# Expert layers of an eight-layer network: rows and gate logits from one product, centred gate tables, and the best two experts by maximum and comparison

### Which function is being tuned?

```python
def _ln_t(v, eps=1e-05):
    m = jnp.mean(v, axis=-1, keepdims=True)
    s = jnp.var(v, axis=-1, keepdims=True)
    return (v - m) / jnp.sqrt(s + eps)
...
# layer 1 (8 experts; the shares are the softmax over all eight)
logits = jnp.einsum('bsd,ed->bse', x, gate_w)
probs = jax.nn.softmax(logits, axis=-1)
topk_probs, topk_idx = jax.lax.top_k(probs, TOP_K)
...
# layers 4 and 5 (8 experts; shares scaled to a sum of one)
rw, sel = jax.lax.top_k(probs, TOP_K)
rw = rw / jnp.sum(rw, axis=-1, keepdims=True)
...
# layer 7 (16 experts; rows are queries, shares are sigmoids)
router_logits = x.reshape(T, Edim) @ w_router.T
gate_logits, assign = jax.lax.top_k(router_logits, TOP_K)
q = (x.reshape(T, Edim) @ w_mh.T).reshape(T, H, D)
...
gates = jax.nn.sigmoid(gate_logits)
```

### What was edited?

The tables of gates and of queries are centred (their mean over the channels is subtracted) once, in layer 1, and no longer corrected with column sums. The gate table of the layer is copied beside the identity matrix, so that one product of a tile with both gives the transposed half and the logits. The best two experts come from a maximum, a comparison and a tie-break, for all sixteen tiles at once, in place of MAX8 and an index search for each tile. The Exp and the shares move behind the expert table. In layer 7 the rows need no correction on VectorE, and each unit is stored when it is ready; the count products of every layer now wait for the last rows too.

```diff
--- before.py
+++ after.py
@@ Core.__init__
-        self.ident, self.mean_m, self.ones, self.ltri = (small.take(P) for _ in range(4))
+        self.gate_last = small.take(MOST)
+        self.ident = small.take(P)
+        self.gate_first = small.take(MOST)
+        self.mean_m, self.ones, self.ltri = (small.take(P) for _ in range(3))
@@ layer_experts: sync
-            if memory:
-                sp.wait_ge(moved.sem, moved(1))
-            else:
-                sp.wait_ge(rows_ready.sem, rows_ready(u + 1))
+            sp.wait_ge(rows_ready.sem, rows_ready(u + 1))
@@ gpsimd, at its start
+        if layer != 1:
+            nc.gpsimd.tensor_copy(k.gate_first[:, 0:n], gate_w[:, 0, :])
+            nc.gpsimd.tensor_copy(k.gate_last[:, MOST - n:], gate_w[:, 1, :])
+            pool.drain().then_inc(gates_ready.sem, 1)
@@ row_psum
+        return k.PS[:, u % 2 * 4 + tt, 0:2 * piece].rearrange("p (t n) -> p t n", t=CT)[:, :, 0:P]
+    def query_psum(u, tt):
         return k.PS[:, u % 2 * 2 + tt // 2, tt % 2 * CH:(tt % 2 + 1) * CH]
@@ tensor
-        for ct in range(CT):
-            mm = nc.tensor.matmul(bank(7)[:, 0:n], k.ones, gate_w[:, ct, :], start=ct == 0, stop=ct == CT - 1)
-        if memory:
-            for ct in range(CT):
-                mm = nc.tensor.matmul(bank(5)[:, 0:CH], k.ones, k.mh_w[:, ct, :], start=ct == 0, stop=ct == CT - 1)
-        mm.then_inc(sums_psum.sem, 1)
+        if layer == 1:
+            for i, table in enumerate([*k.gates, k.mh_w]):
+                out = bank(i // 4 + 6)[:, i % 4 * MOST:i % 4 * MOST + table.shape[-1]]
+                for ct in range(CT):
+                    mm = nc.tensor.matmul(out, k.mean_m, table[:, ct, :], start=ct == 0, stop=ct == CT - 1)
+            mm.then_inc(sums_psum.sem, 1)
+        gate_and_unit = k.WS[:, 0:2 * MOST + P]
+        pe.wait_ge(gates_ready.sem, gates_ready(1))
         for u in range(UNITS):
...
             for tt in range(TT):
-                for ct in range(CT):
-                    nc.tensor.transpose(row_psum(u, tt)[:, ct * P:(ct + 1) * P], k.X[:, ct, u * UNIT + tt * P:u * UNIT + (tt + 1) * P], ident)
-            for tt in range(TT):
                 t = u * TT + tt
-                x = k.X[:, :, t * P:(t + 1) * P]
-                for ct in range(CT):
-                    mm = nc.tensor.matmul(bank(6)[:, t * n:(t + 1) * n], x[:, ct], gate_w[:, ct, :], start=ct == 0, stop=ct == CT - 1)
+                out = bank(u % 2 * 4 + tt)
+                nc.tensor.matmul(out[:, 0:piece], k.X[:, 0, t * P:(t + 1) * P], gate_and_unit[:, MOST:MOST + piece], start=True, stop=False, skip_group_check=True)
+                mm = nc.tensor.matmul(out[:, P:P + piece], k.X[:, 1, t * P:(t + 1) * P], gate_and_unit[:, MOST - n:MOST + P], start=False, stop=True, skip_group_check=True)
             mm.then_inc(rows_psum.sem, 1)
...
+        pe.wait_ge(rows_ready.sem, rows_ready(UNITS))
         pe.wait_ge(mask_ready.sem, mask_ready(1))
@@ vector
-        V.tensor_copy(gate_sum, bank(7)[:, 0:n])
-        if memory:
-            V.tensor_copy(query_sum, bank(5)[:, 0:CH])
+        if layer == 1:
+            dve.wait_ge(sums_psum.sem, sums_psum(1))
+            for i, table in enumerate([*k.gates, k.mh_w]):
+                mean = bank(i // 4 + 6)[:, i % 4 * MOST:i % 4 * MOST + table.shape[-1]]
+                V.tensor_tensor(table, table, spread(mean, 1, CT), ALU.subtract)
...
+            dve.drain().then_inc(gates_ready.sem, 1)
...
+                V.tensor_copy(probs[:, bass.ds(u * TT, TT), :], k.PS[:, s * 4:s * 4 + TT, P:P + n])
                 dve.drain().then_inc(stats_ready.sem, 1)
...
-        V.tensor_tensor(probs, logits, spread(rstd, 2, n), ALU.mult)
-        V.tensor_tensor(prod, spread(gate_sum, 1, TILES), spread(shift, 2, n), ALU.mult)
...
-        for t in range(TILES):
-            V.max(top[:, t, :], probs[:, t, :])
-        dve.drain()
-        for t in range(TILES):
-            V.max_index(k.IDX[:, t, :], top[:, t, :], probs[:, t, :])
...
+        V.tensor_scalar(backwards, k.iota[:, 0:n], -1.0, float(n), ALU.mult, ALU.add)
+        V.tensor_tensor(probs, probs, spread(rstd, 2, n), ALU.mult)
+        dve.drain()
+        values = probs
+        for c, top in enumerate((best, second)):
+            V.tensor_reduce(top, values, AX.X, ALU.max)
+            dve.drain()
+            V.tensor_tensor(own[c], values, spread(top, 2, n), ALU.is_equal)
+            dve.drain()
+            V.tensor_tensor(own[c], own[c], spread(backwards, 1, TILES), ALU.mult)
+            dve.drain()
+            V.tensor_reduce(red, own[c], AX.X, ALU.max)
+            dve.drain()
+            V.tensor_tensor(own[c], spread(backwards, 1, TILES), spread(red, 2, n), ALU.is_equal)
+            dve.drain()
+            if c == 0:
+                V.scalar_tensor_tensor(prod, own0, -1e30, probs, ALU.mult, ALU.add)
+                dve.drain()
+                values = prod
         V.tensor_tensor(mask, own0, own1, ALU.add).then_inc(mask_ready.sem, 1)
+        V.tensor_tensor(expo, second, best, ALU.subtract)
+        if layer == 1:
+            V.tensor_tensor(lifted, probs, spread(best, 2, n), ALU.subtract)
+        if memory:
+            V.tensor_copy(share[:, :, 0], best)
+            V.tensor_copy(share[:, :, 1], second)
...
-            for t in range(TILES):
-                V.scalar_tensor_tensor(rows[:, t, :], query_sum, shift[:, t:t + 1], rows[:, t, :], ALU.mult, ALU.add)
-            dve.drain().then_inc(moved.sem, 1)
+        dve.drain().then_inc(shifted.sem, 1)
...
+        if not memory:
+            dve.wait_ge(probs_ready.sem, probs_ready(1))
+            if layer == 1:
+                V.tensor_reduce(total, lifted, AX.X, ALU.add)
+            else:
+                V.tensor_scalar(total, expo, 1.0, None, ALU.add)
+            dve.drain()
+            V.reciprocal(share[:, :, 0], total)
+            dve.drain()
+            V.tensor_tensor(share[:, :, 1], share[:, :, 0], expo, ALU.mult)
@@ scalar
+        elif layer == 1:
+            nc.scalar.activation(expo, expo, ACT.Exp)
+            nc.scalar.activation(lifted, lifted, ACT.Exp).then_inc(probs_ready.sem, 1)
         else:
-            nc.scalar.activation(probs, probs, ACT.Exp).then_inc(probs_ready.sem, 1)
+            nc.scalar.activation(expo, expo, ACT.Exp).then_inc(probs_ready.sem, 1)
```

More of the change, by code:

```diff
@@ L120, in __init__ @@
         self.XU = self.SQ[1]
-        self.WS = sb("WS", P, 9344)
-        self.IDX = sb("IDX", P, TILES, 8, dtype=U32)
+        self.WS = sb("WS", P, 9376)
+        self.IDX = sb("IDX", P, TT, 8, dtype=U32)
         self.PLACE = sb("PLACE", P, TILES * 4, dtype=I32)
@@ L127, in __init__ @@
         self.PS = ctx.enter_context(nc.psum_tensor("PS", [P, 8, 512], F32))
-        small = Carver(self.WS, 0, 9344)
-        self.ident, self.mean_m, self.ones, self.ltri = (small.take(P) for _ in range(4))
+        small = Carver(self.WS, 0, 9376)
+        self.gate_last = small.take(MOST)
+        self.ident = small.take(P)
+        self.gate_first = small.take(MOST)
+        self.mean_m, self.ones, self.ltri = (small.take(P) for _ in range(3))
         self.iota = small.take(PIX)
@@ L670, in layer_experts @@
     rstd, shift = keep.take(TILES), keep.take(TILES)
-    gate_sum, counts, n_chunks, ends, first = (keep.take(n) for _ in range(5))
+    backwards, n_chunks, ends, first = (keep.take(n) for _ in range(4))
+    total, expo = keep.take(TILES), keep.take(TILES)
+    lifted = keep.take(TILES, n) if layer == 1 else None
     chunk_of = keep.take(TILES * 2)
@@ L676, in layer_experts @@
     ahead = at_places.take(chunks)
-    red, top = keep.take(TILES), keep.take(TILES, 8)
+    red, best, second = (keep.take(TILES) for _ in range(3))
     probs, pos, prod = (keep.take(TILES, n) for _ in range(3))
@@ L686, in layer_experts @@
     tile_counts, running = keep.take(n, TILES), keep.take(n, TILES)
-    resets = probs.rearrange("p t n -> p (t n)")
-    query_sum = tile_counts.rearrange("p n t -> p (n t)")
+    resets = pos.rearrange("p t n -> p (t n)")
+    piece = P + n
     xc = [at_work.take(CH) for _ in range(DEPTH)]
@@ L695, in layer_experts @@
     mix_t = [at_end.take(CT, UNIT) for _ in range(2)]
+    gates_ready = Count(k, "gates_ready", 1)
     rows_psum, stats_ready, std_ready, shift_ready, rows_ready = (
         Count(k, name, UNITS) for name in ("rows_psum", "stats_ready", "std_ready", "shift_ready", "rows_ready"))
-    sums_psum, probs_ready, mask_ready, count_ready, tokens_psum, table_ready = (
-        Count(k, name, 1) for name in ("sums_psum", "probs_ready", "mask_ready", "count_ready", "tokens_psum", "table_ready"))
+    sums_psum = Count(k, "sums_psum", 1) if layer == 1 else None
+    probs_ready, mask_ready, count_ready, tokens_psum, table_ready = (
+        Count(k, name, 1) for name in ("probs_ready", "mask_ready", "count_ready", "tokens_psum", "table_ready"))
     one_hot_ready = Count(k, "one_hot_ready", PARTS)
@@ L705, in layer_experts @@
```

(52 more changed lines are left out.)

### What did one profiled run look like?

How to read it: one execution, slowest core, us unless ns; L and a number is a source line. 1 busy time by engine, 2 the same in 40 slices (tenths; PEclk the granted TensorE clock), 3 DMA queues, 4 the chain that set the end, 5 groups by cost and what they waited for, 6 DMA issues and landing times.

```text
span 2095.3 us, 21760 instructions
## 1 busy us (share of the span) xinstructions
PE 1584.9 (76%) x6178; PEld 1052.4 (50%) x6179; DVE 1007.1 (48%) x1867; ACT 698.8 (33%) x1220; POOL 328.0 (16%) x384
## 2 busy tenths in 40 slices
PE   5877549999995788766677664896489964776894
PEld 2554445767673545433334224464457742365782
DVE  3233352222224546439999995444533343255552
ACT  2233322333333464243433412232223323112442
POOL 0000002222211000000000000463044400004660
PEclk9877559999997799877878876898589977867997
DMA  8000051110102000123333325124411120111223
GB/s 287 1 0 0 9 192 36 33 35 31 35 20 88 0 0 1 78 94 101 102 118 94 111 70 201 63 86 128 161 58 63 61 95 27 28 40 59 89 82 128
DMA packets 91429, 152.07 MB, mean 73 GB/s; under 512 B 22701, under 2 KB 70510, under 8 KB 90222
## 3 DMA queue, kind: packets, MB, share of 16 engines
q1 hardware_dynamic: 74062, 107.66, 15.5%
q0 software_dynamic: 15744, 43.01, 6.3%
q10 hardware_dynamic: 1568, 0.71, 0.1%
HBM read 116.45 MB, written 34.90 MB: 72 GB/s over the span
## 4 chain that ended last, share of the span: by engine, by line
PE 59%; DVE 19%; DVEq 7%; ACT 6%; DMA 3%; issue 3%; SPq 1%; ACTq 1%; POOL 0%; POOLq 0%
PE PS L843 13%; PE PS L864 11%; DVE W L2137 7%; DVEq L2135 4%; PE PS L852 4%; PE PS L464 3%; PE PS L203 3%; PE PS L839 3%; PE PS L1302 2%; PE PS L793 2%; PE PS L862 2%; PE PS L825 2%; PE PS L505 2%; DMA W<-rows_y 2%; DVE W L2131 1%
## 5 line engine op out<-in xcount | busy, mean ns | idle before, releaser
L756 POOL DMA_INDIRECT S<-rows_x,SOURCE x164 | 158.9, 969 | 1268.4 <-DVE SOURCE L1029 1198.4
L843 PE MATMUL PS<-W,S 128*128 x624 | 295.9, 608 | 6.4 <-DVE S L1034 3.6
L864 PE MATMUL PS<-W,S 128*128 x1092 | 254.9, 380 | 0.4 <-DVE S L1059 0.4
L2028 PE MATMUL PS<-W,WS 128*128 128x512 f32 x256 | 163.6, 798 | 94.0 <-DVE W L2140 94.0
L1034 DVE COPY S<-PS 128x256 f32<-128x256 f32 x164 | 69.6, 424 | 318.0 <-PE PS L825 318.0
L760 POOL DMA_INDIRECT rows_y<-S,TARGET x164 | 161.2, 983 | 379.5 <-DVE S L1057 226.8
L864 PEld LDWEIGHTS PS<-W,S 128*128 128x128 f32 x1092 | 198.8, 191 | 23.0 <-issue 1.0
L843 PEld LDWEIGHTS PS<-W,S 128*128 128x128 f32 x624 | 120.6, 195 | 111.3 <-issue 105.8
L1137 ACT ACTIVATE S<-PS 128x512 f32<-128x512 f32 (+1 forms) x125 | 66.3, 530 | 282.6 <-PE PS L843 199.4
L2028 PEld LDWEIGHTS PS<-W,WS 128*128 128x128 f32 x256 | 62.9, 258 | 186.7 <-DVE W L2140 111.1
L2137 DVE TENSOR_TENSOR_SCAN W<-W 128x2048 f32<-128x2048 f32 x32 | 141.6, 4424 | 2.4
(11 more groups left out here) (411 smaller groups left out, 2382.4 us busy)
## 6 DMA issues: line engine op xcount, KB each, us to landing
W<-in_w SPq DMA_DIRECT2D x2, 8192.0 KB, 25.1
W<-rows_y SPq DMA_DIRECT2D x32, 512.0 KB, 7.4
W<-in_w SPq DMA_DIRECT2D x4, 4096.0 KB, 13.0
W<-rows_bc SPq DMA_DIRECT2D x32, 512.0 KB, 5.0
WS<-rows_bc SPq DMA_DIRECT2D x32, 512.0 KB, 4.1
rows_x<-S SPq DMA_DIRECT2D x16, 512.0 KB, 5.8
W<-in_w SPq DMA_DIRECT2D x2, 2048.0 KB, 18.6
S<-rows_x,SOURCE POOLq DMA_INDIRECT x164, 2.8
```

Of the source, the lines that this page charges most:

```text
L756: pool.indirect_dma_start(xc[j % DEPTH], None, k.dram["rows_x"], bass.IndirectOffsetOnAxis(k.SOURCE[:, j:j + 1], 0)).then_inc(xc_loaded[j ...
L843: mm = nc.tensor.matmul(up_bank(s)[:, b * 512:(b + 1) * 512], xct[:, ct, :], w1[:, ct, bass.ds(e, 1), b * 512:(b + 1) * 512], start=ct == ...
L864: mm = nc.tensor.matmul(out[:, 0:CH], ht[s][:, f, :], w2[:, bass.ds(e, 1), f, :], start=f == 0, stop=f == inner - 1)
L2028: mm = nc.tensor.matmul(bank(ct), ident, h_all[g % 2][:, ct, n % group, :], start=False, stop=n == states - 1)
```

### How long did it take before?

| what | value |
|---|---|
| time, median of 3 runs | 2097.25 us (2097.19 to 2098.65) |
| profiled execution | 2097.15 us, span 2095.3 us |
| TensorE products | 1584.9 us busy, 76% of the span |
| VectorE | 1007.1 us busy, 48% |
| ScalarE | 698.8 us busy, 33% |
| chain that ended last | PE 59%, DVE 19%, DVEq 7%, ACT 6%, DMA 3% |
| lines 843 and 864 (chunk loops) | 295.9 and 254.9 us busy |

### Did it help?

The changed kernel takes 2061.33 us (median of 4 runs, 2058.52 to 2071.65) against 2097.22 us (4 runs, 2097.19 to 2098.65). The profiled execution is the slowest of the four, 2071.65 us.

A forecast was written before the change was run, and what follows sets the result against it. It took the routing heads before the chunk loops as the only place changed, their units paced by TensorE. Head gains 3.5 + 8.3 + 8.8 + 13 = 33.6 us gave 2063.5 us, range 2056 to 2073, 8 times in 10.

The forecast's parts named there:

- Dropping the column sums: Saves 0.4 to 0.9 us in the second and third eight-expert heads and 2 us in the last head.
- Units paced by TensorE: Routing heads: sixteen merged instructions take 3.4 to 4.0 us a unit instead of 5.0 to 5.4.
- The clock of TensorE, taken as given: Routing heads: no term for a changed clock; last layer's query products counted at 15.98 us.
- Which head gains what from the units: Units take off 5 us in an eight-expert layer, 4 in the third, 6 us in the last.
- the forecast's own terms (5 - 0.2 + 4.7 - 0.75 + 0.4): Second head: units 5, logits copy 0.2 back, choice 4.7, shares 0.75 back, column sums 0.4; stated 8.3 us.
- The choice of experts: Eight-expert heads: 9.5 us becomes thirteen steps, 4.8 us, so 4.7 us go three times; hidden in the last layer.
- Shares behind the expert table: Eight-expert heads: the shares move behind the tables and cost 0.75 us there.
- "Some microseconds of slack": Row stores in the heads: some microseconds of slack are left.
- The means of all tables in the first layer: First head: five means, some twenty instructions at 0.214 us or more, and subtractions add about 5.2 us before its units.
- The pass over the rows: Last head: the 6.42 us row correction goes; count products waiting for the last rows take back 1.5 us.
- Slower after all: Chunk loops lose clock to denser heads: 551 us take 7% longer, about 2102 us; chance of slower 0.02.

### Why was the prediction right, and where single steps missed?

The forecast was 2063.5 us in a range of 2056 to 2073 us; measured were 2061.33 us against 2097.22 us. The sum came out right because the heads of the expert layers (from the last addition to X to the write of SOURCE) lie in the open: chunk loops and other layers wait for them. The main cause of the gain is that each tile is now turned and gated by one merged product. With transposes and gate products put back alone, the kernel took 2086.54 us, about 24 of the 36 us, and the four heads were 22.5 us longer. The new choice of experts is second: with the old softmax, MAX8 and index search put back alone it took 2073.93 us, about 12 us. Dropping the VectorE pass over the rows of the last layer is third: with the pass put back alone that head was 5.5 us longer; the kernel took 2064.99 us, an interval that overlaps with that of the changed kernel. Dropping the column sums is worth about 4 us in three heads by the timelines (0.5, 0.9 and 2.7 us, the last priced at 2 us; no run took this apart), and the means in the first head cost about 6 us.

- **Units paced by TensorE, 5.0 us down to 3.4 to 4.0 us: right at the lower clock, where a unit of merged products took 3.6 us, but two things were left out.** The first made the gain smaller. TensorE shares its two bank sets with ScalarE, which scales the rows, and in the three eight-expert heads it now waits 3.27, 3.42 and 3.42 us for those rows before its third unit, where it waited 0.60, 1.55 and 0.20 us before. In the first head TensorE's work in the units fell from 20.5 to 13.1 us, but the time from the first unit product to the last step of the statistics only from 23.7 to 19.7 us, 4.1 us instead of the forecast 5.
- **The clock of TensorE, taken as given: missed, and this made the gain larger.** With transposes the granted clock stood at 0.50 (its lower level, 1.2 GHz; 1.00 is 2.4 GHz) in the unit loop of the last layer though TensorE was busy for all of it; with merged products it stood at 0.74, a unit took as little as 2.0 us (eight products, 0.245 us from one to the next), and the query products behind them ran at 1.00 and took 14.08 us instead of 15.98 us. So the last head gave 17.4 us instead of 13: 1.9 us from the query products, 1.1 us from the units (7.1 instead of 6), 0.7 us from the column sums, 0.4 us from the pass over the rows, and the rest in small pieces. When the transposes were replaced by ordinary products with the identity and the gates left apart, the last head's clock was 0.90 and its units took 3.58 us with 32 instructions against 5.03 us with 24; but the whole kernel took 2087.9 us, no less than with transposes. The page TensorE: Matmul & The Clock Gate of the Trainium skill, Part 4: PE-mode transpose, says that a transpose does not count as TensorE work in the same way for the clock. The traces agree where transposes stand beside gate products of 8 or 16 columns; but ordinary products in place of transposes did not raise the clock in the first head (0.50 over 27.3 us of work), so the rule alone does not give the clock of a head.
- **Which head gains what from the units: one row misread.** The forecast took 4 us off the third head and 5 us off the second, because the first two units of the third had run faster. In the kernel before it is the second head that has the fast units. The first eight transposes of the second and of the third head:

```profile
1267.31 1.07 PE L788 MATMUL PS<-WS,X 128*128 128x128 f32 x8
...
1470.52 1.95 PE L788 MATMUL PS<-WS,X 128*128 128x128 f32 x8
```

Measured were 4.0 us in the second and 5.4 us in the third. Read rightly, the row would have given the third head 5 us, which is 1.0 of the 1.5 us by which it beat its forecast (10.3 instead of 8.8 us). For the second head the forecast's own terms (5 - 0.2 + 4.7 - 0.75 + 0.4) add up to 9.2 us and not to the stated 8.3 us; this slip and the misread row cancel, so that this head came close is in part luck.

- **The choice of experts, 9.5 us down to 4.8 us in three layers and hidden in the last: right.** It takes 4.7 us in each of the three, in thirteen short steps of 0.36 us. What made it shorter is above all that the softmax is no longer ahead of it: with the old choice put back, the softmax took 4.44 us in the second head, 2.74 us of them waiting for ScalarE's Exp, and MAX8 with the index search up to the mask 4.44 us, against 4.01 us for the maxima and comparisons. In the kernel before, the softmax took 3.9 us of that head (1289.43 to 1293.31 us), the search 4.4 us and the correction with the column sums 0.6 us. In the last layer it ran beside the query products and cost nothing in either kernel.
- **Shares behind the expert table, 0.75 us: right**, 0.78 us in the first head.
- **"Some microseconds of slack" for the row stores: wrong in the second expert layer.** There the shorter chain met the stores, which run beside the load of that layer's weights, and VectorE waited 0.71 us for them. The head gave 7.5 instead of 8.3 us:

```profile
1304.90 1.46 DVE L1003 TENSOR_TENSOR S<-S,WS 128x1248 bf16<-128x1248 f32 x1 [0.71 <-DMA rows_x<-S]
```

- **The means of all tables in the first layer, priced at 5.2 us more ahead of its units: 6.1 us.** From the first of these products to the first unit product it takes 7.0 us (267.41 to 274.43 us); before, from the first column sum, it took 0.9 us (259.20 to 260.08 us). The twenty instructions took 5.49 us, 0.27 us each where I had counted 0.214 us or a little more, and the subtractions and copies on VectorE 1.34 us. With the 0.9 us that the units gave less, the first head gave 2.0 instead of 3.5 us.
- **The pass over the rows, 6.42 us less 1.5 us for the count products that now wait, 4.9 us: right to half a microsecond.** The distance from the last scaled row to the copy of the counts went from 6.6 to 1.2 us.
- **Slower after all, if the chunk loops lost clock (about 2102 us): did not happen.** The granted clock of the four chunk loops was 0.95, 0.89, 0.93 and 0.91 before and 0.96, 0.89, 0.93 and 0.91 after. The first took 345.4 us before and 344.5 us after, the next two stayed within 0.3 us, and the last took 189.4 us instead of 186.7 us, for which no run shows a cause.

The errors of the four heads (+1.5, +0.8, -1.5 and -4.4 us against the forecast) partly cancel. That the total came within 2.2 us is therefore luck in part: what the step on the clock left out was partly paid back by the wait for the banks, the means and the row stores.

### What carries over to other kernels?

Before a chain of small products is priced, read the granted clock of its stretch, and ask what it may become: here fewer products gained twice, once by their number and once by the clock (0.50 with transposes, 0.74 with merged products in the last head). Tables that stand still can carry the identity beside them, so that a turned tile and its logits come from one product. When a chain is shortened, look up which wait beside it ends next: here the scaled rows that free the banks (3.3 to 3.4 us) and, in one layer, the row stores (0.71 us). In a selection that lies in the open, look first for steps that do not decide it: the softmax ahead of the search cost about 4 us, and the faster search gave 0.4 us.

### What did the runs show of the hardware that was not expected?

- The clock of TensorE did not follow its busy share. In the units of the last head it was 0.50 with 20.00 of 20 us busy (transposes and 16-column products) and 0.74 with 11.31 of 13 us busy (144-column products). Which property of the ordinary products raises it, and why it did not in the first head when the tiles were turned by ordinary products with the gates apart (27.33 of 30 us busy, 0.50), stays open.
- Two executions with the same code differ in stages that the change does not touch. The last addition to X of the first layer of the network, the same code in all six kernels, starts at 257.92 us in the profiled execution before, at 266.13 us after, and at 266.12 (transposes back), 257.56 (turned by ordinary products), 257.44 (old choice back) and 276.59 us (pass over the rows back) in the others. The mean granted clock from 26 to 258 us was 0.77, 0.75, 0.75, 0.77, 0.77 and 0.74 in the same order: where it was lower, the layer ended later. The kernel before, which kept within 1.5 us beside the changed kernel, ran from 2092.62 to 2111.96 us beside the experiments. A single pair of profiled executions would therefore have put the gain at 25.5 us where the medians say 35.9 us; comparing head by head gives 37.2 us.
